# Relu of group 1 ahead of group 0, and TensorE's scan rows written out, in a spectral and a scanned convolution

**Trace summary.** One profiled execution on the slowest core, in us unless ns is written; L12 is line 12 of the kernel. 1 busy time (PEld: TensorE's weight loads), 2 busy tenths in 40 slices (PEclk: granted clock), 3 DMA queues, 4 the chain that ended last, 5 costly groups with the idle time before them and its releaser, 6 DMA issues.

```text
span 3828.5 us, 107527 instructions
## 1 busy us (share of the span) xinstructions
PE 3432.3 (90%) x38156; PEld 1780.0 (46%) x38156; DVE 2521.6 (66%) x4789; ACT 2053.6 (54%) x4100; POOL 56.4 (1%) x96
## 2 busy tenths in 40 slices
PE   6988888946749999999999999999999999999998
PEld 2333333335625555545545544455444545555444
DVE  4555555515328777777777777677777777777776
ACT  4555555534525555555555555555555555555554
POOL 1000000000000000000000000000000000000000
PEclk9999999957879999999999999999999999999999
DMA  9999999947877777777777777777777776777774
GB/s 367 369 362 367 358 370 366 323 53 138 184 199 221 216 218 211 211 213 206 212 218 216 212 216 211 204 211 216 213 217 210 220 214 199 216 220 216 216 222 140
DMA packets 1283928, 897.30 MB, mean 234 GB/s; under 512 B 118065, under 2 KB 1232177, under 8 KB 1250481
## 3 DMA queue, kind: packets, MB, share of 16 engines
q1 hardware_dynamic: 1280384, 887.05, 76.6%
q0 software_dynamic: 3120, 3.76, 0.3%
HBM read 584.43 MB, written 306.18 MB: 233 GB/s over the span
## 4 chain that ended last, share of the span: by engine, by line
PE 74%; DMA 12%; SPq 6%; issue 5%; DVE 2%; ACT 1%; DVEq 0%; ACTq 0%
PE ps L573 39%; PE ps L534 13%; DMA arena<-in_x_dram 11%; PE ps L594 8%; PE ps L417 7%; PE ps L551 6%; SPq L291 1%; SPq L307 1%; SPq L256 1%; PE ps L506 1%; SPq L325 1%; SPq L268 1%; PE ps L489 1%; DMA row_spectra<-arena 1%; DVE arena L935 1%
## 5 line engine op out<-in xcount | busy, mean ns | idle before, releaser
L573 PE MATMUL ps<-arena,conv_w 64*64 64x512 f32 x12288 | 1563.5, 610 | 105.3 <-issue 105.2
L696 ACT ACTIVATE arena<-ps,bias 128x512 f32<-128x512 f32 x1024 | 686.7, 687 | 1191.6 <-DVE arena L935 1189.3
L935 DVE SCALAR_TENSOR_TENSOR arena<-ps,neg_bias,arena 128x512 f32<-128x512 f32 x1022 | 720.5, 747 | 667.3 <-PE ps L573 667.3
L573 PEld LDWEIGHTS ps<-arena,conv_w 64*64 64x64 f32 x12288 | 718.6, 135 | 844.3 <-issue 783.2
L948 DVE TENSOR_TENSOR arena<-ps,arena 128x512 f32<-128x512 f32 x1024 | 657.5, 684 | 27.9 <-PE ps L594 17.3
L534 PE MATMUL ps<-arena,tables 64*64 64x512 f32 x4096 | 562.0, 619 | 40.1 <-DVE arena L927 37.5
L417 PE MATMUL ps<-arena,tables 128*64 128x512 f32 x2048 | 491.1, 633 | 110.3 <-DMA arena<-in_x_dram 110.2
L650 ACT ACTIVATE arena<-arena 128x512 f32<-128x512 f32 x640 | 409.8, 644 | 323.2 <-DMA arena<-in_x_dram 317.2
L594 PEld LDWEIGHTS ps<-tables,arena 64*128 64x128 f32 x8192 | 336.3, 139 | 432.2 <-issue 432.1
L712 ACT ACTIVATE arena<-ps,norm 128x256 f32<-128x256 f32 x1024 | 492.4, 568 | 2.8 <-PE ps L551 2.8
L594 PE MATMUL ps<-tables,arena 64*128 64x64 f32 x8192 | 449.6, 229 | 2.6 <-issue 2.0
(11 more groups left out here) (70 smaller groups left out, 1003.2 us busy)
## 6 DMA issues: line engine op xcount, KB each, us to landing
arena<-in_x_dram SPq DMA_DIRECT2D x256, 1024.0 KB, 8.9
arena<-in_x_dram SPq DMA_DIRECT2D x1024, 256.0 KB, 4.3
out_dram<-arena SPq DMA_DIRECT2D x512, 256.0 KB, 3.0
out_dram<-arena SPq DMA_DIRECT2D x1024, 128.0 KB, 2.3
row_spectra<-arena SPq DMA_DIRECT2D x16, 2048.0 KB, 22.3
arena<-row_spectra SPq DMA_DIRECT2D x128, 256.0 KB, 3.2
arena<-in_L_conv_W_dram SPq DMA_DIRECT2D x32, 128.0 KB, 4.4
arena<-modes_out SPq DMA_DIRECT2D x32, 128.0 KB, 4.1
```

Of the source, the lines that this page charges most:

```text
L573: last = nc.tensor.matmul(ps[4 + g][to:to + 64, :], conv[rows, m, :], moving(g, m)[rows], start=(m == 0), stop=(m == 2))
L696: nc.scalar.activation(r[g][t_slot % 2], ps[4 + g][:, :], ACT.Relu, bias=bias[:, 0:1]).then_inc(r_done, 1)
L935: nc.vector.scalar_tensor_tensor(u[g][:, :, :, 1:P + 1], ps[4 + g][:, :].rearrange("p (a q j) -> p a q j", a=2, q=2), neg_bias[:, 0:1], gx ...
```

**Starting point.**

- median of 3 runs: 3824.83 us (3814.97 to 3835.05)
- profiled execution, its own time: 3830.4 us
- its span: 3828.5 us
- mean granted TensorE clock: 0.943 of full speed
- TensorE (PE) busy: 3432.3 us (90%)
- VectorE (DVE) busy: 2521.6 us (66%)
- ScalarE (ACT) busy: 2053.6 us (54%)
- instruction queue q8: 6.05 MB

**Computes.**

```python
# x: (8, 512, 512, 32) float32
x = x + L0(gn(x))        # rfft2, the lowest 32x32 modes mixed by W, irfft2
x = x + L1(gn(x))        # a scan over the 512 image rows:

def step(carry, row):                    # row: (8, 512, 32)
    r = relu(conv_row(row + carry) + b)  # 5 taps along the width, 32 -> 32 channels
    return r, r                          # r is the next row's carry
```

**Patch.** ScalarE takes the relu of group 1 first, as soon as the convolution of group 1 is done; the relu of group 0 comes second, after VectorE has formed group 0's u. VectorE forms group 1's u after group 1's relu. TensorE therefore waits for both relus ahead of a row's convolution, and `transpose_r` counts them in the new order. TensorE's 30 passes of the loop become straight code; VectorE, ScalarE and the queues of SyncE keep their loops.

```diff
             def convolve(t):
                 pe.wait_ge(u_done, 2 * t + 1)
-                wait(pe, r_done, 2 * t - 1)
+                wait(pe, r_done, 2 * t)
                 for m in range(3):
                     for g in range(G):
                         if m == 0 and g == 1:
                             pe.wait_ge(u_done, 2 * t + 2)
-                            wait(pe, r_done, 2 * t)
...
             def transpose_r(t, t_slot, g):
-                pe.wait_ge(r_done, 2 * t + g + 1)
+                pe.wait_ge(r_done, 2 * t + 2 - g)
...
             pe.wait_ge(conv_in, 16 * 20)
-            steps(0)
-            with pe.Fori(1, H // STEPS - 1) as it:
+
+            for it in range(H // STEPS):
                 steps(it)
-            steps(H // STEPS - 1)
...
             def relu(t, t_slot, g):
-                if isinstance(t, int) and t == H - 1:
-                    act.wait_ge(conv_done, 2 * t + g + 1)
-                else:
-
-                    act.wait_ge(u_done, 2 * t + g + 3)
+                act.wait_ge(conv_done, 2 * t + g + 1)
+
+                if g == 0 and not (isinstance(t, int) and t == H - 1):
+                    act.wait_ge(u_done, 2 * t + 3)
                 wait(act, rt_done, t - 1)
...
                     t = STEPS * it + s
+                    relu(t, s, 1)
                     relu(t, s, 0)
-                    relu(t, s, 1)
...
                 dve.wait_ge(conv_done, 2 * t + g + 1)
+                if g == 1:
+                    dve.wait_ge(r_done, 2 * t + 1)
```

**Predicted.** TensorE was taken to bound the kernel in the scan: 3825 - 160 (its loop's returns) + 40 (exposed VectorE and ScalarE returns) + zero for the crossing = 3705 us, range 3620 to 3795.

**After the run.** Change in run time: -6.6%.

Run side by side, the changed kernel took 3573.99 us (3568.80 to 3577.93, 4 runs) and the kernel before 3828.57 us (3814.97 to 3835.05, 4 runs). The ratio is 0.9339, 95% interval 0.9309 to 0.9368: 255 us or 6.6% faster. The predicted 3705 us was 131 us too high, and the range, which began at 3620 us, missed the time.

What follows compares the result with a forecast made beforehand.

Steps and rivals of the forecast that it cites:

- the return of TensorE's loop: Scan, every 16 rows: 105.2 us idle for issue plus about 55 us of slow convolutions; writing rows out removes at most 160 us.
- 40 us taken off for the returns of VectorE and ScalarE: Their kept scan loops, returning in 3 to 4 us, become exposed and give back 31 x 1.3 = 40 us.
- the crossing counted as zero: Relu order in each scan row: last gate 0.1 us earlier, but both relus gate the convolution's start; net zero.
- the 4.92 us of the kernel before: One scan row from one convolution to the next, bounded by TensorE, with VectorE's and ScalarE's work hidden beside it: 4.92 us.

**Why the prediction was wrong.**

**The main cause.** Two separate costs left the scan: TensorE's loop no longer has to return, and its convolutions no longer wait in their middle for the second relu. Writing TensorE's rows out, with nothing else, took the kernel from 3834.24 to 3673.19 us: 161 us, the larger part. Crossing the relus on top of that brought 3573.99 us: another 99 us. (The two times come from two sets of runs, whose medians for the kernel before differ by 6 us; by the ratios to it, 0.9587 and 0.9339, the second part is 95 us.) After both, a row takes 4.74 us, which is TensorE's own work (2.58 us of convolution and 2.16 us of the rest) with no wait in it; the windows of the changed kernel show the engine busy all the time at full clock (window, its length, busy us and count of PE, PEld, DVE, ACT and POOL, granted clock, DMA share, GB/s):

```profile
2500.00:2800.00 300.00, 300.00 (x4048) 148.99 (x4040) 250.38 (x444) 186.30 (x315) 0.00 (x0) 1.00 0.83 236
```

**Right: the return of TensorE's loop.** The prediction summed 105 us of waits on issue and 29 convolutions at a lower rate, 1.9 us each, to 160 us. Measured with that part alone: 161 us. Both terms hold one by one: with the loop written out, idle time ahead of the convolutions fell from 105.3 to 1.4 us and TensorE's busy time from 3432.3 to 3376.3 us. The first term is the loop's branch, which took 4.4 us in the median (3.7 to 5.3 us over the 29 returns) in TensorE's instruction stream. The second is what follows it. In one return the engine waited 4.20 us on issue, came back at a granted clock of 0.50 (1.2 GHz), and the convolution took 5.60 us in place of 2.58. The clock's level is part of the price: TensorE was busy at full clock up to the gap. The Trainium skill, TensorE: Matmul & The Clock Gate, section "What's actually happening", gives the same two levels, 1.2 GHz after idling and 2.4 GHz when busy, and the trace agrees with 0.50 and 1.00.

That the gap is a matter of fetching instructions is borne out by the instruction queue: it moved 6.05 MB in 369 packets with the loop, 6.03 MB in 368 with the loop and the crossed relus, and 4.80 MB in 293 in the four kernels whose TensorE rows are written out. The 76 packets more over 29 returns are 2.6 packets, or 1.25 MB / 29 = 43 KB, at each. The Trainium skill, Runtime: NRT & Kernel Launch, section "Instruction fetch mechanics", says that a taken branch to a target outside what is held must wait for a DMA of that part of the code, while straight code is fetched ahead; the packets and the gap that goes away agree.

**Wrong: 40 us taken off for the returns of VectorE and ScalarE.** The prediction supposed 3 to 4 us for each of their returns, from no row of their own, took 1.3 us of it as exposed, and counted 31 returns where each loop has 29. Writing both loops out as well gave 3580.25 us against 3573.99 us, no gain at all, so the term was zero. Their branches show why. The first two lines are those of VectorE and ScalarE in the changed kernel (count; ns, shortest, median and longest; first and last start), the third is VectorE's at one return in the kernel before:

```profile
L979 DVEq COMPARE_BRANCH  x30: 50/56/56, 1290.6 to 3490.2; - x30
L728 ACTq COMPARE_BRANCH  x30: 40/45/45, 1289.3 to 3488.9; - x30
L980 DVEq COMPARE_BRANCH  x1: 56/56/56, 2563.5 to 2563.5; - x1
```

A return costs these engines some 0.05 us. The third line also shows that the prediction looked for VectorE's return in the wrong place: it set it behind the work that starts at 2564.50 us, and the branch stands at 2563.5 us, ahead of that work.

What sets the loops apart is in a second instruction queue, q14, whose traffic alone grew when these two engines' rows were written out: with their loops kept it moved nothing between 1310 and 3400 us, through 27 returns, and with their rows written out 55 packets. So their bodies are not fetched again, while q8 moves more with TensorE's loop than without it. The bodies differ in length: between two branches of the kernel before the trace has 2202 instructions on TensorE, 180 on VectorE and 165 on ScalarE. That the length decides is likely but not shown, since TensorE's loop was not run with a shorter body.

**Wrong: the crossing counted as zero.** The prediction said that after the crossing the last gate of the next convolution would open 0.1 us earlier, and that the stricter wait ahead of the convolution would eat it. With TensorE's rows written out the crossing was worth 3673.19 - 3573.99 = 99 us. With the 40 us this is 139 us, against a miss of 131. Two things were mis-sized.

- The last gate opens 0.5 to 0.7 us earlier. In the kernel before, the second relu ended 2.14 us after VectorE's first u began (2501.90 to 2504.04); after, the relus end 1.47 us and the u of group 1 1.60 us after it (2364.21, 2365.68 and 2365.81). The prediction gave both engines until 1.9 to 2.0 us after the convolution's end; ScalarE was done 1.51 and VectorE 1.64 us after it (2364.17). Group 1's relu starts only 0.05 us after group 0's u, so the two engines run side by side nearly from the start.
- What the old order cost was in the trace and was not counted. The chain of the kernel before has convolutions of two lengths, and the timeline has weight loads in the middle of the longer one:

```profile
2503.92 3.02 PE ps L573 x23
...
2509.10 2.58 PE ps L573 x24
```

```profile
2504.11 0.22 PEld L573 LDWEIGHTS ps<-arena,conv_w 64*64 64x64 f32 x6 [0.21 <-issue]
```

These loads come 0.07 us after the second relu's end at 2504.04, for which group 1's part of the convolution had to wait. With only the loop removed, convolutions still alternated between 2.58 and about 2.9 to 3.0 us, and the mean row was 4.927 us, 0.18 us above the later 4.745 us: 511 x 0.18 = 93 us, nearly all of the 99. The prediction took the 4.92 us of the kernel before as TensorE's own pace, where 4.74 us is the sum of its pieces.

That the end of the last relu was the gate is shown by the kernel with the old order, TensorE's rows written out, and all waits gathered ahead of the convolution: 3757.83 us, with rows of 5.09 us and the weight loads 0.07 us behind the last relu. The changed kernel has its relu waits there too, and it is 184 us faster, because its relus have ended in time: its weight loads start at 2365.75, 0.07 us after the last relu, yet 0.40 us ahead of the matmuls at 2366.15, so they are hidden.

**What stays open.** With TensorE's loop kept the crossing brought only 58 us (3834.24 to 3776.47), since the gaps at the returns grew: 134.5 us of idle time ahead of the convolution against 105.3. Those 29 us are most of the 41 us between 99 and 58. The branch itself took longer, 5.6 us in the median against 4.4; no run tells why.

**What to carry to other kernels.**

Compare the mean period of a steady stage with the sum of the bounding engine's own pieces on the chain: a busy engine at 4.93 us a row had 0.19 us of stalls in it, and they repeat 512 times. A hardware loop on the bounding engine can be paid in its gap and again in the clock after it, so look at how long the loop's branch takes and at the first work behind it. Ask this of each loop by itself: one whose branch takes 0.05 us may stay, as two did here. When two engines read the results of two groups, let them take the groups in opposite order, provided the last reader then ends before the bounding engine needs the banks.

**What the runs showed of the hardware that was not expected.**

- ScalarE took up group 1's bank 0.05 us after VectorE took up group 0's, although the program issues group 1's last matmuls behind group 0's. Working side by side on `ps[4]` and `ps[5]` slowed neither: the mean u went from 747 to 751 ns and the mean relu from 687 to 688 ns.
- In one and the same kernel a taken loop branch took 3.7 to 5.3 us on TensorE and 0.04 to 0.06 us on VectorE and ScalarE. With the slower work behind it, a return of TensorE cost some 5.5 us (161 us over 29).
- The convolutions behind the 29 returns took between 3.04 and 5.63 us on the chain. The wait alone does not settle it: at two returns the clock did not fall, though the engine had waited 3.55 and 3.07 us on issue. At the first of them the granted clock was 1.00 from 1970.00 to 1977.10 us, and the convolution took 3.04 us; at another, after 3.54 us, it took 5.55 us.
